# Swin block on one core: the ends before and after the main loop laid out anew

## Chip, cores, metric

One NeuronCore of a Trainium2 chip runs the whole program. The metric is device time in microseconds for one launch; the time of a kernel is the median of its runs.

## The reference

One Swin transformer block in float32 on x of shape 16 x 56 x 56 x 192 (window 7 x 7, shift 3, 6 heads of 32):

```python
xn = layernorm(x, ln1_w, ln1_b)
xs = jnp.roll(xn, shift=(-SHIFT, -SHIFT), axis=(1, 2))       # then cut into windows of 49 tokens
qkv = xw @ qkv_w + qkv_b
attn = softmax(einsum('bhqd,bhkd->bhqk', q, k) * scale)
o = einsum('bhqk,bhkd->bhqd', attn, v) @ proj_w + proj_b     # windows put back, rolled back
x = shortcut + o
h = gelu(layernorm(x, ln2_w, ln2_b) @ mlp_w1 + mlp_b1, approximate=False)
x = x + (h @ mlp_w2 + mlp_b2)
```

## The kernel before

The image rows are cut into 128 groups: one group is a row of 8 windows, 392 tokens, held as 4 blocks of 98 tokens on the partitions. Every large product is made of matmuls on a high part and a low part of both operands (a value rounded to the matmul's type, and what the rounding left), so the weights are split once at the start (`high_weight` on ScalarE, `low_weight` on VectorE) and the activations are split in every group.

The work is one hand-written pipeline over the iterations `body(i, parity)`, written once for each engine. In iteration i the engines attend for group i (scores `s`, values `v`, softmax, transposes of the probabilities `turn_probs`), apply the probabilities of group i - 1 (`pv`), project them (`proj`) and add the residual, and run the MLP of group i - 2 (`transposes2`, `mlp1`, `gelu`, `mlp2`, `turn_result`, store). It also prepares group i + 1 (`transposes1`, `qk`) and normalises and loads group i + 2. The order on an engine is the order of the calls in its `body`, and semaphores alone tie the engines together. `iterations` (line 253) writes iterations 0 to 3 out, runs 4 to 125 as a hardware loop of two bodies each, and writes out 126 to 129; in 128 and 129 nothing attends any more and two MLPs are left.

Names and lines that matter here:

- SyncE (lines 299 to 343) issues the loads of x and of the small vectors, and in `body` the load of group i + 2, once `z1_done` and `xb_done` of group i are there, and the stores.
- ScalarE first issues the loads of all four weights (lines 741 to 747), then waits for `cols_ready` and splits the qkv weights (line 749).
- GpSimd (`pool`): `add_proj_bias` (line 363) makes xb = xin + the projection bias; its first call, for group 0, stands ahead of the loop (line 400). `normalise` (line 276) scales the probabilities, `rstd` makes the reciprocal deviations, `gelu_parts` the low parts of four of the six gelu chunks.
- VectorE: `columns`, `offset_bias`, `stats1`, `apply1`, `low_weight`, then in `body` the scores, row sums, residual, statistics, the low parts and the last sums. `low_weights_1` and `low_weights_2` run in iteration 0, around `low_parts1(1)` (lines 630 to 636). The projection bias `projbv` is made ahead of the loop (line 526).
- TensorE: `offsets` (line 831) multiplies a weight with the layer norm's bias: for qkv ahead of the loop (line 1007), for the MLP's first layer in iteration 0 (line 1052). `proj_offset` is ahead of the loop (line 1018).
- In iterations 128 and 129 the MLPs of groups 126 and 127 follow each other: `transposes2`, `mlp1`, `mlp2`, `turn_result` of one, then of the other.

Of the kernel before, what the change touches and what calls it, by code (L numbers as in the profile page):

```python
# [39 lines left out]
def swin_kernel(nc, x, ln1_w, ln1_b, qkv_w, qkv_b, proj_w, proj_b, ln2_w, ln2_b, mlp_w1, mlp_b1, mlp_w2,  # L40
                mlp_b2, out):
    with ExitStack() as ctx:
# [78 lines left out]
        H = (0, 1, 4, 5, 6, 7)  # L121
        Y = (6, 7)
# [6 lines left out]
        OFFSETS = (7, 7)  # L129
# [62 lines left out]
        def wait(eng, s, per_group, group, k):  # L192

            v = group * per_group + k
            if not isinstance(v, int) or v > 0:
                eng.wait_ge(s, v)

# [55 lines left out]
        def iterations(eng, body, first=4, after=GROUPS - 2):  # L253

            for i in range(first):
                body(i, i % 2)
            with eng.Fori(0, (after - first) // 2) as j:
                body(j * 2 + first, 0)
                body(j * 2 + first + 1, 1)
            for i in range(after, GROUPS + 2):  # L260
                body(i, i % 2)

# [3 lines left out]
        def mixes(i):  # L266
            return not isinstance(i, int) or 1 <= i <= GROUPS
# [27 lines left out]

        block = ctx.enter_context(nc.Block())
# [3 lines left out]
        def _(sp):  # L300
# [19 lines left out]
            row(projb[:, :], proj_b, 0, [[0, PART], [1, C]], projb_loaded)  # L320
# [4 lines left out]
            load_x(0, 1, 1)  # L325

            def body(i, parity):

                if not isinstance(i, int) or i < GROUPS - 2:
                    nxt = i + 2  # L330
                    wait(sp, z1_done, 1, i, 1)
                    wait(sp, xb_done, 1, i, 1)
                    load_x(nxt // ROWS_W, nxt % ROWS_W, parity)
                if feeds(i):
                    prev = i - 2
                    wait(sp, yo_done, 2, prev, 2)
                    for p0, np_, blocks, off, ap in moves(prev // ROWS_W, prev % ROWS_W):
                        sp.dma_start(bass.AP(out.tensor, off, ap), yo[p0:p0 + np_, parity, blocks, :])\
                          .then_inc(stored[parity], 16)

            iterations(sp, body)
            sp.wait_ge(stored[0], 16 * MOVES * (GROUPS // 2))
            sp.wait_ge(stored[1], 16 * MOVES * (GROUPS // 2))
# [4 lines left out]
        def _(pool):  # L348
# [71 lines left out]
            iterations(pool, body)  # L420


        @block.vector
        def _(dve):
# [30 lines left out]
            def low_wide2(grp):  # L455

                wait(dve, zh2_done, 3, grp, 1)
                dve.tensor_tensor(zl2[:, :], ps[:, T2, 0:M], zh2[:, 0, :].bitcast(F32), ALU.subtract)\
                   .then_inc(zl2_done, 1)

            def low_narrow2(grp):

                for odd in range(2):
                    hi, lo = slice(64 * odd, 64 * odd + 64), slice(64 - 64 * odd, 128 - 64 * odd)
                    wait(dve, zh2_done, 3, grp, 2 + odd)
                    last = dve.tensor_tensor(blocks_of(zh2[lo, 1, :], odd), stacked(ps[hi, T2 + 1, 0:M // 2]),
# [25 lines left out]
            def offset_bias(n, added, tiles):  # L492

                dve.wait_ge(bias_mm, n + 1)
                for p, lo, hi, at in tiles:
                    last = dve.tensor_tensor(biasf[0:p, lo:hi], ps[0:p, OFFSETS[n], lo:hi], added[0:p, at:at + hi - lo], ALU.add)
# [11 lines left out]

            columns(0, cols1)
            stats1(0, 0)  # L510
# [4 lines left out]
            low_parts1(0)  # L515
            columns(1, cols2)
            offset_bias(0, bias1, ((128, Q0, QK1 + 1, 0), (B, V1, V1 + 1, V1)))
# [6 lines left out]
            dve.wait_ge(projb_loaded, 16)  # L524
            dve.wait_ge(projb_mm, 1)
            dve.tensor_tensor(projbv[:, :], ps[0:PART, PROJ_OFFSET, 0:C], projb[:, :], ALU.add).then_inc(projb_ready, 1)
# [59 lines left out]

            def row_sums(i, half):
# [6 lines left out]

            def body(i, parity):
                prev = i - 2
                if attends(i):
                    scores(i, 0)
                if mixes(i):

                    wait(dve, oh_ready, 2, i - 1, 2)
                    dve.tensor_tensor(by_window_parity(ol[:, :]), outputs(0), by_window_parity(oh[:, 0, :]).bitcast(F32),
                                      ALU.subtract).then_inc(ol_ready, 1)
                    dve.tensor_tensor(by_window_parity(oh[64:128, 1, :]), outputs(1)[0:64],  # L604
                                      by_window_parity(oh[0:64, 1, :]).bitcast(F32), ALU.subtract).then_inc(ol_ready, 1)
                if attends(i):
                    scores(i, 1)
# [3 lines left out]
                if attends(i):  # L611
                    row_sums(i, 0)
                    row_sums(i, 1)
                    normalise(dve, i, 1)
                if more(i):
                    apply1(i + 1, 1 - parity)
                if mixes(i):

                    wait(dve, xb_done, 1, i - 1, 1)
                    wait(dve, yo_done, 2, i - 3, 2)  # L620
                    wait(dve, z2_done, 1, i - 2, 1)
                    for half in range(2):
                        residual(i - 1, 1 - parity, half)
                    wait(dve, x2_done, 2, i - 1, 2)
                    norm_stats(x2[:, 1 - parity, :, :], st2, mv2, bn2, mv2_done, i - 1)
# [4 lines left out]
                if not mixes(i) and attends(i):  # L630
# [3 lines left out]
                if not mixes(i) and attends(i):  # L634
                    low_weights_2()
                    offset_bias(1, bias2, ((128, HID0, HID0 + KC, 0),))
                if mixes(i):
                    z2_pieces = []
                    for h in range(BLOCKS // 2):
# [443 lines left out]
```

## Time and profile before

| what | value |
|---|---|
| median of 3 runs | 2993.93 us (2991.17 to 2994.59) |
| the profiled execution, its own time | 2994.5 us |
| its span in the profile | 2992.4 us |
| mean granted TensorE clock | 0.992 |
| TensorE busy (matmul) | 2942.3 us, 98% |
| VectorE busy | 2669.3 us, 89% |
| ScalarE busy | 2276.4 us, 76% |
| GpSimd busy | 1434.7 us, 48% |

The span runs from the first to the last instruction of the profiled execution; about 2 us of its own time lie outside it. A line of the chain of waits or of the timeline begins with the start in us from the span's start and the duration in us; PE is TensorE's matmul, PEld its weight load, DVE VectorE, ACT ScalarE, POOL GpSimd, SP SyncE, a q behind a name its instruction queue. L855 is line 855 of the kernel before.

### The profile page before, as it was taken

How to read it: one execution, taken by the hardware profiler on the slowest of the kernel's cores; microseconds unless marked ns; L12 is line 12 of the kernel's file. 1: busy time of each engine (PE TensorE's matmuls, PEld its weight loads, DVE VectorE, ACT ScalarE, POOL GpSimd, SP SyncE). 2: the span in 40 equal slices, each digit the busy share in tenths (PEclk: the TensorE clock that was granted, in tenths of full speed). 3: DMA queues.
4: the chain of work that ended last, by engine and by line, in shares of the span. 5: the costliest groups of instructions: out<-in, count | busy, mean ns of one | idle time of the engine just before them, and what ended most of it. 6: DMA issues, size and time to landing. Idle time of an engine off the chain costs nothing.

```text
span 2992.4 us, 115822 instructions
## 1 busy us (share of the span) xinstructions
PE 2942.3 (98%) x43446; PEld 2873.1 (96%) x43446; DVE 2669.3 (89%) x6802; ACT 2276.4 (76%) x4493; POOL 1434.7 (48%) x1678
## 2 busy tenths in 40 slices
PE   6999999999999999999999999999999999999997
PEld 5999999999999999999999999999999999999997
DVE  5899999999999999999999999999999999999994
ACT  3777777777777777777777777777777777877775
POOL 2445454554544455454444545445444554544452
PEclk8999999999999999999999999999999999999998
DMA  1010011001001000100100010010011001001000
GB/s 48 21 31 26 24 28 29 24 25 31 25 24 30 27 24 26 30 24 24 30 26 24 27 29 24 24 31 25 24 28 28 24 26 30 25 24 30 27 21 17
DMA packets 109325, 79.78 MB, mean 27 GB/s; under 512 B 7294, under 2 KB 108782, under 8 KB 109294
## 3 DMA queue, kind: packets, MB, share of 16 engines
q1 hardware_dynamic: 107682, 77.18, 9.6%
q10 hardware_dynamic: 1612, 2.16, 0.2%
q8 instruction: 22, 0.36, 0.1%
q14 instruction: 9, 0.07, 0.0%
HBM read 40.78 MB, written 38.54 MB: 27 GB/s over the span
## 4 chain that ended last, share of the span: by engine, by line
PE 98%; ACT 1%; DVE 1%; ACTq 1%; issue 0%; DVEq 0%
PE ps L855 35%; PE ps L858 16%; PE ps L962 5%; PE ps L886 5%; PE ps L927 5%; PE ps L928 5%; PE ps L935 5%; PE ps L982 5%; PE ps L936 5%; PE ps L929 5%; PE ps L818 3%; PE ps L826 2%; PE ps L943 2%; PE ps L947 1%; PE ps L828 1%
## 5 line engine op out<-in xcount | busy, mean ns | idle before, releaser
L394 POOL TENSOR_TENSOR gl<-g,gh 128x392 fp32r<-128x392 f32 x512 | 566.9, 1129 | 308.5 <-ACT gh L704 308.5
L855 PE MATMUL ps<-zh,w 128*128 128x392 f32 x3072 | 698.7, 342 | 0.6 <-ACT zh L666 0.6
L855 PEld LDWEIGHTS ps<-zh,w 128*128 128x128 f32 x3072 | 551.4, 188 | 0.8 <-ACT zh L666 0.8
L279 POOL TENSOR_TENSOR prob<-prob,rcp 128x588 f32<-128x588 f32 x128 | 152.0, 1187 | 750.2 <-DVE rcp L593 750.2
L698 ACT ACTIVATE g<-ps,biasf 128x392 f32<-128x392 f32 x768 | 396.9, 592 | 131.0 <-PE ps L855 131.0
L855 PE MATMUL ps<-zh1c,wqkv 128*128 128x392 f32 x1536 | 362.6, 345 | 4.0 <-DVE zh1c L452 4.0
L704 ACT ACTIVATE gh<-g 128x392 fp32r<-128x392 f32 x768 | 355.5, 551 | 0.0
L386 POOL CAST zh<-zh1c 128x392 fp32r<-128x392 f32 x256 | 133.7, 522 | 444.9 <-DVE z L442 428.9
L584 DVE TENSOR_TENSOR gl<-g,gh 128x392 fp32r<-128x392 f32 x256 | 289.2, 1168 | 18.3 <-ACT gh L704 18.3
L858 PE MATMUL ps<-wqkv,zh 128*114 128x192 f32 x2048 | 288.4, 268 | 2.5 <-DVE prob L550 2.0
L855 PEld LDWEIGHTS ps<-zh1c,wqkv 128*128 128x128 f32 x1536 | 281.4, 190 | 5.7 <-issue 4.3
L764 ACT ACTIVATE oh<-ps 128x392 fp32r<-128x392 f32 x128 | 67.9, 531 | 282.8 <-PE ps L982 282.8
L927 PE MATMUL ps<-gh,w2h 128*128 128x392 f32 x768 | 273.1, 356 | 2.1 <-ACT g L698 2.1
L377 POOL TENSOR_TENSOR rs<-ve,mhalf 98x4 f32<-98x4 f32 x256 | 260.2, 1017 | 20.1
L855 PE MATMUL ps<-zl,w 128*128 128x392 f32 x768 | 263.9, 344 | 0.0
L928 PE MATMUL ps<-gh,w2l 128*128 128x392 f32 x768 | 262.0, 341 | 0.0
L935 PE MATMUL ps<-gl,w2h 128*128 128x392 f32 x768 | 261.5, 341 | 0.0
L936 PE MATMUL ps<-gl,w2s 128*128 128x392 f32 x768 | 261.4, 340 | 0.0
L858 PEld LDWEIGHTS ps<-wqkv,zh 128*114 128x114 f32 x2048 | 258.6, 182 | 2.2 <-issue 2.2
L929 PE MATMUL ps<-gh,w2s 128*128 128x392 f32 x768 | 260.2, 339 | 0.0
L858 PE MATMUL ps<-wproj,oh 128*98 128x192 f32 x2048 | 251.5, 253 | 1.6 <-DVE oh L604 1.6
L545 DVE TENSOR_REDUCE mx<-ps 128x12 f32<-128x588 f32 x256 | 197.3, 771 | 55.4 <-PE ps L886 51.4
(111 smaller groups left out, 7556.9 us busy)
## 6 DMA issues: line engine op xcount, KB each, us to landing
xin<-in_x SPq DMA_DIRECT2D x128, 147.0 KB
out<-yo SPq DMA_DIRECT2D x128, 147.0 KB
xin<-in_x SPq DMA_DIRECT2D x128, 71.2 KB
out<-yo SPq DMA_DIRECT2D x128, 71.2 KB
xin<-in_x SPq DMA_DIRECT2D x128, 54.8 KB
out<-yo SPq DMA_DIRECT2D x128, 54.8 KB
xin<-in_x SPq DMA_DIRECT2D x128, 18.8 KB
out<-yo SPq DMA_DIRECT2D x128, 18.8 KB
```

The source lines that it names most:

```text
L377: pool.tensor_tensor(rs[:, :], ve[:, :], mhalf[:, :], ALU.pow).then_inc(rs_done, 1)
L394: pool.tensor_tensor(gl[:, m, :], g[:, m, :], gh[:, m, :].bitcast(F32), ALU.subtract)\
L584: dve.tensor_tensor(gl[:, m, :], g[:, m, :], gh[:, m, :].bitcast(F32), ALU.subtract)\
L698: act.activation(g[:, m, :], ps[:, H[m], 0:M], ACT.Gelu, bias=biasf[:, HID0 + m:HID0 + m + 1])\
L704: act.activation(gh[:, m, :], g[:, m, :], ACT.Copy).then_inc(gh_done, 1)
L855: last = pe.matmul(dst, cols(w, part), act_, start=(n == 0), stop=(n == 4))
L858: last = pe.matmul(dst, act_[:, tokens], cols(w, part), start=(n == 0), stop=(n == 4))
L927: pe.matmul(wide, w2h[:, k, :], gh[:, k, :], start=(k == 0), stop=False)
L928: pe.matmul(wide, w2l[:, k, :], gh[:, k, :], start=False, stop=False)
L929: pe.matmul(narrow, w2s[:, k, :], gh[:, k, :], start=(k == 0), stop=False)
L935: pe.matmul(wide, w2h[:, k, :], gl[:, k, :], start=False, stop=(k == KC - 1))
L936: last = pe.matmul(narrow, w2s[:, k, :], gl[:, k, :], start=False, stop=(k == KC - 1))
```

## The change

The weights of the MLP are loaded from SyncE's queue, behind x of group 1 and the projection bias's vector; ScalarE issues only the qkv and projection weights and then runs one small activation of its own. The qkv offsets are made in two steps: those of q and k ahead of the loop, those of v in iteration 0, and `transposes1(0)` stands ahead of them. `proj_offset`, `proj_bias` and `add_proj_bias(0, 0)` move into iteration 0, on GpSimd behind its `normalise`. The MLP's offsets go in two parts into iterations 0 and 1; the splits of the MLP's weights move from iteration 0 to iteration 1. The hardware loop begins with iteration 2 (its waits are shifted by starting counts, which TensorE's first instructions give to eight semaphores), so that iterations 0, 1, 126 and 127 are written out. Iterations 128 and 129 are replaced by one hand-woven order for the MLPs of groups 126 and 127, in which VectorE and not ScalarE makes the high parts of gelu (`high_gelu`) and the last group uses other PSUM banks.

```diff
+        def iterations(eng, body):
+            for i in range(2):
                 body(i, i % 2)
-            with eng.Fori(0, (after - first) // 2) as j:
+            with eng.Fori(0, (GROUPS - 4) // 2) as j:
+                body(j * 2 + 2, 0)
+                body(j * 2 + 3, 1)
+            for i in range(GROUPS - 2, GROUPS):
                 body(i, i % 2)
...
SyncE
-            row(projb[:, :], proj_b, 0, [[0, PART], [1, C]], projb_loaded)
...
             load_x(0, 1, 1)
+            row(projb[:, :], proj_b, 0, [[0, PART], [1, C]], projb_loaded)
+            load_weight(sp, W1, raw_w1, mlp_w1)
+            sp.dma_start(w2[:, :, :], mlp_w2.rearrange("(k p) n -> p k n", p=128)).then_inc(weight_loaded[W2], 16)
...
GpSimd
-            pool.wait_ge(projb_ready, 1)
-            add_proj_bias(0, 0)
...
                     normalise(pool, i, 0)
+                if starts(i):
+                    pool.wait_ge(projb_ready, 1)
+                    add_proj_bias(0, 0)
...
             iterations(pool, body)
+            rstd(mv2, ve2, rs2, mv2_done, ve2_done, rs2_done, LAST, z2_done)
+            gelu_parts(LAST - 1, range(POOL_GL))
+            gelu_parts(LAST, range(POOL_GL))
...
VectorE
+            def high_gelu(prev):
+                wait(dve, y_done, 1, prev - 1, 1)
+                for m in range(KC):
+                    wait(dve, g_done, KC, prev, m + 1)
+                    dve.tensor_copy(gh[:, m, :], g[:, m, :]).then_inc(gh_done, 1)
...
+                scores(i, 0)
+                if starts(i):
+                    offset_bias(1, bias1, ((128, V0, V0 + 1, V0), (B, V1, V1 + 1, V1)))
...
+                scores(i, 1)
+                if starts(i):
+                    proj_bias()
...
-                if not mixes(i) and attends(i):
+                if first_mix(i):
                     low_weights_1()
                 if more(i):
                     low_parts1(i + 1)
+                if first_mix(i):
                     low_weights_2()
...
             iterations(dve, body)
+            low_wide2(LAST - 1)
+            output_lows(LAST)
+            low_narrow2(LAST - 1)
+            mix(LAST, 1)
+            high_gelu(LAST - 1)
+            apply2(LAST, 1)
+            last_gelu_parts(LAST - 1)
+            low_wide2(LAST)
+            low_narrow2(LAST)
+            narrow_result(LAST - 1)
+            result(LAST - 1, 0)
+            high_gelu(LAST)
+            last_gelu_parts(LAST)
+            narrow_result(LAST)
+            result(LAST, 1)
...
ScalarE
+            def high_output(grp, part):
+                wait(act, proj_done, 2, grp - 1, 2)
+                wait(act, pv_done, 1, grp, 1)
+                rows = slice(0, 128 - 64 * part)
+                act.activation(by_window_parity(oh[rows, part, :]), outputs(part)[rows], ACT.Copy).then_inc(oh_ready, 1)
...
-            load_weight(W1, raw_w1, mlp_w1)
-            act.dma_start(w2[:, :, :], mlp_w2.rearrange("(k p) n -> p k n", p=128)).then_inc(weight_loaded[W2], 16)
+            act.wait_ge(ident_ready, 2)
+            act.activation(spare[:, :], ident[0:1, 0:1], ACT.Exp).then_inc(spare_done, 2)
...
+                    high_output(i - 1, 0)
+                    high_output(i - 1, 1)
...
-                if not mixes(i) and attends(i):
+                if first_mix(i):
                     high_mlp_weights()
...
             iterations(act, body)
+            high_output(LAST, 0)
+            high_wide2(LAST - 1)
+            high_output(LAST, 1)
+            high_narrow2(LAST - 1)
+            for m in range(KC):
+                gelu(LAST - 1, m)
+            high_wide2(LAST)
+            high_narrow2(LAST)
+            narrow_result(LAST - 1)
+            wide_result(LAST - 1)
+            for m in range(KC):
+                gelu(LAST, m)
+            narrow_result(LAST)
+            wide_result(LAST)
...
TensorE
             columns(0, rows1, rows1_loaded, NROWS1)
+            wait(pe, z1_done, 1, 0, 1)
+            transposes1()
             pe.wait_ge(cols_ready, 1)
             pe.wait_ge(weight_loaded[QKV], 16 * LOADS[QKV])
+            offsets(0, raw_qkv, ((Q0, 0, 0, A), (K0, 0, C, A), (QK1, 0, A, B), (QK1, B, C + A, B)))
...
+                s(i)
+                if starts(i):
+                    pe.wait_ge(bias_ready, 1)
+                    offsets(0, raw_qkv, ((V0, 0, 2 * C, A), (V1, 0, 2 * C + A, B)))
...
+                v(i)
+                if starts(i):
+                    pe.wait_ge(weight_loaded[PROJ_W], 16 * LOADS[PROJ_W])
+                    pe.wait_ge(bias_ready, 2)
+                    proj_offset()
+                    pe.wait_ge(weight_loaded[W1], 16 * LOADS[W1])
+                    offsets(1, raw_w1, HIDDEN[:2], done=False)
                 if mixes(i):
                     proj(i - 1)
+                if first_mix(i):
+                    offsets(1, raw_w1, HIDDEN[2:])
...
             iterations(pe, body)
+            pv(LAST)
+            wait(pe, z2_done, 1, LAST - 1, 1)
+            wait(pe, yo_done, 2, LAST - 2, 2)
+            transposes2(LAST - 1)
+            mlp1_begin(LAST - 1)
+            proj(LAST)
+            mlp1_end(LAST - 1)
+            mlp2_high(LAST - 1)
+            wait(pe, z2_done, 1, LAST, 1)
+            wait(pe, x2_done, 2, LAST, 2)
+            transposes2(LAST)
+            mlp2_low(LAST - 1)
+            mlp1_begin(LAST)
+            turn_result(LAST - 1)
+            mlp1_end(LAST)
+            wait(pe, yo_done, 2, LAST - 1, 2)
+            mlp2_high(LAST)
+            mlp2_low(LAST)
+            turn_result(LAST)
```

`mlp1_begin` is passes 0 to 2 of the first four chunks of `mlp1` (12 matmuls), `mlp1_end` the other 18; `mlp2_high` is the 18 matmuls on gh, `mlp2_low` the 12 on gl. `LAST` is 127. The other functions of these names hold what stood in `body` before.

## Rows read from the trace of the kernel before

**Rows 1.** The page, share of the span on the chain that ended last

```profile
PE 98%; ACT 1%; DVE 1%; ACTq 1%; issue 0%; DVEq 0%
```

**Rows 2.** The chain in order of time, two iterations mid-loop: start, us, what

```profile
1511.56 1.15 PE ps L886 x72
...
1518.21 5.41 PE ps L855 x30
...
1534.32 1.15 PE ps L886 x71
```

**Rows 3.** The chain in order of time, iterations 0 to 5

```profile
45.65 5.21 PE ps L855 x15
...
72.44 1.22 PE ps L886 x69
...
96.95 1.67 issue
...
170.91 1.15 PE ps L886 x71
```

**Rows 4.** The page, DMA queues: packets, MB, share of 16 engines

```profile
q8 instruction: 22, 0.36, 0.1%
```

**Rows 5.** Timeline of the start: start, us, what, xcount, idle before and its releaser

```profile
14.76 0.56 PE L835 MATMUL ps<-cols,raw_qkv 128*128 128x1 f32 x2 [2.86 <-DMA raw_qkv<-in_L_conv_qkv_w]
...
16.61 1.28 ACT L727 ACT_TABLE_LOAD   x1 [16.61 <-issue]
...
30.19 1.81 POOL L367 TENSOR_TENSOR xb<-xin,projbv 98x768 f32<-98x768 f32 x1 [5.36 <-DVE projbv L526]
...
32.09 1.88 SPq L312 DMA_DIRECT2D xin<-in_x  x5
...
34.15 1.18 POOL L279 TENSOR_TENSOR prob<-prob,rcp 128x588 f32<-128x588 f32 x1 [0.89 <-DVE rcp L593]
...
38.31 1.14 DVE L429 BATCH_NORM_STATS2 st<-xin 98x6 f32<-98x192 f32 x4 [0.20 <-DMA xin<-in_x]
```

**Rows 6.** The tile of the MLP's raw weight: min/median/max ns, first and last start

```profile
L835 PEld LDWEIGHTS ps<-cols,raw_w x12: 288/333/337, 39.4 to 44.7; 128*128 128x128 f32 x12
```

**Rows 7.** Timeline, VectorE in iterations 0 and 1

```profile
39.85 1.92 DVE L506 SCALAR_TENSOR_TENSOR w<-raw_w,cols,w 128x768 fp32r<-128x768 f32 x2
...
65.78 0.57 DVE L449 TENSOR_TENSOR zl1c<-ps,zh1c 128x392 fp32r<-128x392 f32 x1 [0.28 <-ACT zh1c L659]
```

**Rows 8.** The chain in order of time, iterations 127 to 129

```profile
2920.58 1.15 PE ps L886 x72
...
2945.45 1.08 PE ps L982 x73
...
2983.05 0.58 ACT yn L716
```

**Rows 9.** Timeline of iterations 128 and 129

```profile
2954.92 2.02 ACT L698 ACTIVATE g<-ps,biasf 128x392 f32<-128x392 f32 x4 [4.93 <-PE ps L855]
...
2957.50 3.00 POOL L394 TENSOR_TENSOR gl<-g,gh 128x392 fp32r<-128x392 f32 x3 [15.60 <-ACT gh L704]
...
2960.09 1.31 DVE L584 TENSOR_TENSOR gl<-g,gh 128x392 fp32r<-128x392 f32 x2 [5.49 <-ACT gh L704]
...
2962.36 2.27 DVE L442 TENSOR_SCALAR z<-x,mv,rs 98x192 f32<-98x192 f32 x6 [0.96 <-issue]
```

**Rows 10.** Stretches of the end: busy us by engine, PEclk, DMA share, GB/s

```profile
2950.00:2952.00 2.00, 2.00 (x14) 2.00 (x14) 0.64 (x2) 0.00 (x0) 0.00 (x0) 0.50 0.08 25
```

**Rows 11.** Timeline of one iteration mid-loop, around the projection

```profile
1491.55 0.51 ACT L765 ACTIVATE oh<-ps 64x392 fp32r<-64x392 f32 x1
...
1492.53 0.48 ACT L666 ACTIVATE zh<-ps 128x392 fp32r<-128x392 f32 x1
...
1492.69 0.56 DVE L604 TENSOR_TENSOR oh<-ps,oh 64x392 fp32r<-64x392 f32 x1
...
1493.60 0.34 PE L858 MATMUL ps<-wproj,oh 128*98 128x192 f32 x2
```

More of the change, by code:

```diff
@@ L325, in _, with store @@
             load_x(0, 1, 1)
+            row(projb[:, :], proj_b, 0, [[0, PART], [1, C]], projb_loaded)
+            load_weight(sp, W1, raw_w1, mlp_w1)
+            sp.dma_start(w2[:, :, :], mlp_w2.rearrange("(k p) n -> p k n", p=128)).then_inc(weight_loaded[W2], 16)
+            def store(prev, parity):
+                wait(sp, yo_done, 2, prev, 2)
+                for p0, np_, blocks, off, ap in moves(prev // ROWS_W, prev % ROWS_W):
+                    sp.dma_start(bass.AP(out.tensor, off, ap), yo[p0:p0 + np_, parity, blocks, :])\
+                      .then_inc(stored[parity], 16)
             def body(i, parity):
@@ L334, in body @@
                 if feeds(i):
[L335 to L339, printed above, removed]
+                    store(i - 2, parity)
             iterations(sp, body)
-            sp.wait_ge(stored[0], 16 * MOVES * (GROUPS // 2))
-            sp.wait_ge(stored[1], 16 * MOVES * (GROUPS // 2))
+            store(LAST - 1, 0)
+            store(LAST, 1)
+            wait(sp, stored[0], 16 * MOVES, GROUPS // 2, 0)
+            wait(sp, stored[1], 16 * MOVES, GROUPS // 2, 0)
         @block.gpsimd
@@ L617, in body @@
                 if mixes(i):
[L619 to L625, printed above, removed]
+                    mix(i - 1, 1 - parity)
                 if more(i + 1):
@@ L899, in s, with chunk, mlp1_begin @@
                 last.then_inc(s_done, 1)
-            def mlp1(prev):
-                def chunk(m, passes, waits={}):
-                    return project(ps[:, H[m], 0:M], zh2, zl2, w1, lambda w, part: w[:, part, 128 * m:128 * m + 128],
-                                   passes=passes, waits=waits)
-                first = range(4)
+            def chunk(prev, m, passes, waits={}):
+                return project(ps[:, h_banks(prev)[m], 0:M], zh2, zl2, w1, lambda w, part: w[:, part, 128 * m:128 * m + 128],
+                               passes=passes, waits=waits)
+            def mlp1_begin(prev):
                 wait(pe, zh2_done, 3, prev, 1)
-                for m in first:
+                for m in range(4):
                     if m == 0 and attends(prev + 2):
@@ L1049, in body @@
                     transposes1()
-                if not mixes(i) and attends(i):
-                    pe.wait_ge(weight_loaded[W1], 16 * LOADS[W1])
-                    offsets(1, raw_w1, [(HID0 + k, 0, 128 * k, 128) for k in range(KC)])
                 if feeds(i):
-                    mlp2(prev)
+                    mlp2_high(prev)
+                    mlp2_low(prev)
                 if more(i):
```

219 lines of the change are left out of this document (115 added, 104 removed).

## The prediction

> **What bounds it now.** I read the page first: the chain that ended last is TensorE's for 98% of the span [rows 1]. Then the chain in the middle of the loop: the scores of two neighbouring iterations start 22.76 us apart, filled by matmuls one behind the other, 30 of 392 columns in 5.41 us, 0.18 us each [rows 2]. The change takes no matmul out of an iteration, so the loop's 22.76 us should stay, and what can move lies at the two ends. There I read the chain again, in order of time, and the timeline for what each wait was for. Iteration 2 starts its scores at 72.44 us, iteration 6 at 170.91 [rows 3]; iteration 127 starts at 2920.58 and its last piece of attention, the products with the values, at 2945.45; the last result leaves the last MLP's matmuls at 2983.05 [rows 8]. So there are three terms: up to iteration 2, the first passes through code, and the end behind 2945.45.
>
> **Term 1, up to iteration 2.** The qkv weights have landed at 14.76, where TensorE ends a wait of 2.86 us for them. ScalarE cannot split them before 17.89: it is still issuing the loads of the MLP's weights, and its table load starts at 16.61 and takes 1.28 [rows 5]. The change takes those three loads off ScalarE's queue and loads the table early, so the split starts at 14.7: 3.2 us earlier. Scores, values and the first softmax follow at the same distance. The q and k offsets alone are shorter than all six, and the v offsets fall into iteration 0 between the scores and the first softmax piece, where TensorE waits for VectorE: nothing. The three loads are now on SyncE's queue, ahead of the load of group 2; that one was issued at 32.09 [rows 5], so they have some 18 us from the end of the load of group 1 to be issued and landed, and I cost this at nothing. If that cover were gone, TensorE would stand at the MLP's offsets.
>
> Something else is late instead. The load of group 2 waits for xb of group 0, which GpSimd made at 30.19 in 1.81 us, ahead of its first scaling of probabilities (34.15, 1.18 us) [rows 5]. Now it stands behind that scaling, and on VectorE the row sums before the scaling stand behind `proj_bias`, which waits for TensorE's v and projection offset. The scaling would start at 34.15 - 3.2 = 31.0 at the earliest; with the wait for the offset I count 32.7 (an estimate). Then xb ends 1.18 + 1.81 = 3.0 later, at 34.0 to 35.7 instead of 32.0. The load then took from 32.09 to 38.31, 6.2 us, and VectorE's statistics waited the last 0.20 for it [rows 5]. So group 2 is there at 40.2 to 41.9. Queued behind these statistics on VectorE are the low parts of group 1, for which TensorE's qk(1) waits: statistics 1.5 (38.31 to the next instruction at 39.85), two low parts of 0.57 [rows 5, 7], together 2.7 with the handovers, so qk(1) starts at 43.0 to 44.7. Before it started at 45.65 [rows 3], since TensorE first made twelve pairs of offset products, 39.4 to 45.6 [rows 6]. The gain is 0.9 to 2.6; I take 0.9, because the queues do put the offset first. In both kernels TensorE has idled before and qk(1) runs at the lower clock (15 matmuls in 5.21 us [rows 3]), so its length stays.
>
> In iteration 1 the split of the MLP's first weight (1.92 us) now stands between statistics and low parts of group 2 on VectorE, where only 0.28 us was idle: +1.6 [rows 7]. The second split comes behind those low parts, under the time of qk(2); ScalarE's four splits lie where it waits for the probabilities; the other offsets, about 2 to 4 us, where TensorE waits for the softmax. All three at nothing; without that cover 0.5 each. Term 1: -0.9 + 1.6 = **+0.7**, between -3.2 (all of the early start kept, the split hidden) and +2.5.
>
> **Term 2, first passes.** Iterations 2 to 5 took 170.91 - 72.44 = 98.47 us, 7.4 more than four of 22.76; one of their stalls, 1.67 us in iteration 3 in which TensorE waits for nothing that is profiled, stands in [rows 3]. Iteration 127 took 2945.45 - 2920.58 = 24.87, 2.1 more [rows 8]; 126 took no longer than the loop's. All six run code for the first time, and only 22 packets fetch it in the whole run, against 61 rounds of the loop [rows 4], so I read these as waits for instructions, in first passes alone. Afterwards such passes are iterations 2, 3, 126 and 127: two fewer. Mean excess (7.4 + 2.1) / 6 = 1.6; 6.4 in place of 9.5: **-3.1**. Which pass stalls depends on where the fetched pieces end, which no row shows. From all as in iteration 3 (about 4.8 each) to none that is +9.7 to -9.5; I keep +2 to -7.
>
> **Term 3, the end.** Before, from 2945.45 to the first copy out of the last MLP, 2983.05: 37.6 us [rows 8]. Now, counted from 2945.45: the values' products 1.1, the transposes 0.7, high copies 0.5 and a low part 0.57 bring the third matmul of `mlp1_begin` to 3.0. The granted clock falls to 0.50, the lower level, in 2950 to 2952 [rows 10], behind a thin stretch which the new order shares; so ten matmuls at 0.35 (15 took 5.21 at that level [rows 3]) to 6.5, `proj` 1.9 to 8.4, `mlp1_end` 18 x 0.18 to 11.6, the last gelu to 12.3 (2.02 for four [rows 9]), `mlp2_high` 18 x 0.18 to 15.5. VectorE meanwhile: residual to 9.0, statistics to 10.5, the six new copies to 13.9, z in 2.27 to 16.2 [rows 9], so `transposes2(127)` ends at 16.9: TensorE stands for 0.7. `mlp2_low` to 19.1, `mlp1_begin` 21.2, `turn_result` 21.9, `mlp1_end` 25.1, last gelu 25.8, `mlp2_high` 29.0, `mlp2_low` 31.2, copy out at 31.4. Term 3: 31.4 - 37.6 = **-6.2**; the copy out, the transposes, the last sums and the store behind it are the same. The table loads of iterations 128 and 129 that fall away lay in ScalarE's waits for TensorE (4.93 us idle ahead of gelu [rows 9]): nothing.
>
> The copy from gelu to its high part is new on VectorE. I price it as the subtraction of the same 392 elements, 0.57 [rows 7]; nothing bounds it below but zero, at which z would start at 12.3 in place of 13.9, 0.7 of it on the path. Beside GpSimd's gl (3.00 for three) two of VectorE's own took 1.31 in place of 1.14 and six z 2.27 [rows 9]. The Trainium skill (VectorE: DVE Perf Modes, "Mode 2×_2P — use both read ports for one tensor") has such copies of fp32 run at two elements a cycle; by that the copy is about 0.25 us (estimate from that page) and term 3 is -6.9, the time 2984.6.
>
> **Sum.** +0.7 - 3.1 - 6.2 = -8.6. The profiled execution took 2994.5 and would take 2985.9; the median is 0.6 lower, so 2993.93 - 8.6 = **2985.3**.
>
> **Rivals.** A measurement of this kernel can tell about 0.2%, 6 us, from no change; so faster means below 2987.9.
>
> (a) The early start is kept: group 2 lands before VectorE needs it and the split is hidden. For: the weights' landing is plain. Against: the queue order on GpSimd. Term 1 becomes -3.2: 2981.4. Chance 0.12.
>
> (b) The first passes stall as often as before although they are fewer: each of the four as the average of iterations 3 to 5 (2.5) or worse, with the clock falling behind a stall. Term 2 becomes +0.5 to +2: about 2989.5. For: the stall in 127 stays where it was. Chance 0.22.
>
> (c) VectorE's copies and GpSimd's gl shut each other out. For: the slower gl and z beside each other [rows 9]. A copy then waits out a gl of 1.0, four of them in each group; of that 0.5 to 1 reaches TensorE per group, since `mlp2_high` takes a copy only every 0.53: +1.5, 2986.8. Chance 0.2. The Trainium skill (SBUF — State Buffer, "SBUF: two separate sides") has this as its rule: VectorE in a two-port mode and GpSimd hold one shared port pair as an exclusive lock, each for its whole instruction.
>
> (d) Slower: the loop grows. `high_output` makes ScalarE wait twice more between the two output copies, 122 times. Mid-loop the second copy starts at 1491.55, VectorE's dependent low part ends at 1493.25 and TensorE's projection starts at 1493.60 [rows 11]: 0.35 us of slack. What exceeds it counts 122 times; from 0.07 us over it the gain is gone, from 0.12 it is slower by 0.2%; at 0.15 it is 3003.6. Against: 0.98 us after that copy two more instructions have begun with three waits between [rows 11], as fast as ScalarE works. Chance 0.04.
>
> **How the numbers follow.** The forecast as reckoned has 0.42. Its own spread is about 4 us either way, from the bounds of terms 1 and 2. Faster by over 0.2%: nine tenths of 0.42, all of (a), two thirds of (c), a sixth of (b), together 0.67; slower 0.04; the rest, 0.29, within. The range reaches from (a) with term 2 a little better, 2979, to (b) with a poor term 1, 2991.5.
>
> **What would show it.** Right: in the new profile ScalarE's first split near 14.7; VectorE's statistics of group 2 waiting for a load, issued near 35.7; scores of iteration 2 near 73; between iterations 2 and 6 fewer than 7.4 us over the loop's pace; 22.7 us an iteration; and 31 us from the last values' products to the last copy out. Wrong: iteration 2 before 71 or past 75 (term 1), new stalls of TensorE in 2, 3 or 127 with the lower clock behind them (term 2), TensorE waiting for gh or z in the end (term 3), a longer loop iteration (d).

## The result and the profile after

The changed kernel takes **2984.36 us** (median of 6 runs, 2981.27 to 2986.5) against 2993.92: ratio 0.997, 95% interval 0.9959 to 0.998. One of the six runs behind the 2993.92 took 3725.34 us; the ratio goes without it. The profiled execution took 2986.28 us, its span 2984.1. Line numbers of `s`, `pv` and the copy out are now L972, L1073 and L798. By stages, from the start of the scores:

| stage | before | after | difference | forecast |
|---|---|---|---|---|
| start to scores of iteration 2 | 72.44 | 75.06 | +2.6 | +0.7 |
| iterations 2 to 5 | 98.40 | 92.15 | -6.3 | (term 2) |
| 120 iterations from 6 on | 22.724 each | 22.710 each | -1.7 | 0 |
| iterations 126 and 127, to the values' products of 127 | 47.6 | 50.35 | +2.7 | -3.1 with 2 to 5 |
| from there to the last copy out | 37.60 | 31.92 | -5.7 | -6.2 |

The rounded steps add up to -8.4; the spans differ by 8.3. On the page, the DMA queue that fetches code (packets, MB, share), and the share of the span on the chain that ended last, to be set against [rows 4] and [rows 1]:

```profile
q8 instruction: 17, 0.28, 0.0%
...
PE 97%; DVE 1%; issue 1%; DMA 1%; ACT 0%; POOL 0%; ACTq 0%; SPq 0%; DVEq 0%; POOLq 0%
```

DMA is new on the chain, and the chain in order of time says where (start, us, what), against [rows 3]:

```profile
25.70 8.78 issue
34.52 1.18 POOL prob L297
35.70 2.31 POOL xb L399
...
39.65 4.47 DMA xin<-in_x
44.14 1.15 DVE st L465 x4
...
46.96 5.25 PE ps L941 x15
...
52.73 1.35 PE ps L972 x72
...
66.98 1.83 DVE w L542 x2
...
75.06 1.22 PE ps L972 x72
```

In words: everything up to qk(1) (the 15 matmuls at 46.96) now hangs on GpSimd's scaling of the probabilities, then on xb, then on the load of group 2. The timeline of the start, against [rows 5], shows what the scaling waited for (the last row from a narrower window, with two of z's pieces):

```profile
14.38 1.83 ACT L809 ACTIVATE wqkv<-raw_qkv,cols 128x256 fp32r<-128x256 f32 x5 [8.50 <-DMA raw_qkv<-in_L_conv_qkv_w]
...
31.61 0.85 PE L928 MATMUL ps<-raw_proj,biasf 128*98 128x192 f32 x2
...
33.14 0.36 DVE L564 TENSOR_TENSOR projbv<-ps,projb 98x192 f32<-98x192 f32 x1 [2.92 <-PE ps L929]
...
34.52 1.18 POOL L297 TENSOR_TENSOR prob<-prob,rcp 128x588 f32<-128x588 f32 x1 [8.81 <-DVE rcp L638]
...
35.66 2.34 POOL L399 TENSOR_TENSOR xb<-xin,projbv 98x768 f32<-98x768 f32 x1
...
36.25 2.16 DVE L478 TENSOR_SCALAR z<-xin,mv,rs 98x192 f32<-98x192 f32 x2
```

The split starts early, as forecast. But VectorE stands 2.92 us in `proj_bias`, its row sums queued behind, until TensorE has made v(0) and the offset; and most of v(0) runs at the lower clock, 0.53 of full on average (busy us by engine, PEclk, DMA share, GB/s):

```profile
29.00:32.00 3.00, 3.00 (x19) 2.91 (x17) 1.19 (x2) 0.56 (x2) 0.00 (x0) 0.53 0.03 10
```

The chain in iterations 126 and 127 (against [rows 8]) has a stall of TensorE in each. After the first, the 40 products of `v` and the projection (L944) take 6.37 us in place of 3.78, at a granted clock of 0.58:

```profile
2894.39 1.71 issue
...
2897.92 6.37 PE ps L944 x40
...
2922.78 1.26 issue
...
2924.59 3.78 PE ps L944 x40
...
2942.85 1.06 PE ps L1073 x74
```

The timeline of the end (against [rows 9]), the second row from a window that shows the fourth copy alone:

```profile
2951.86 6.03 DVE L630 CAST gh<-g 128x392 fp32r<-128x392 f32 x6
...
2952.66 3.84 DVE L630 CAST gh<-g 128x392 fp32r<-128x392 f32 x1
...
2953.30 2.98 POOL L426 TENSOR_TENSOR gl<-g,gh 128x392 fp32r<-128x392 f32 x3
...
2956.55 0.45 PE L1014 MATMUL ps<-gh,w2h 128*128 128x392 f32 x1 [1.10 <-DVE gh L630]
...
2957.80 1.62 DVE L478 TENSOR_SCALAR z<-x,mv,rs 98x192 f32<-98x192 f32 x6
```

One copy took 3.84 us and ended 0.2 us behind GpSimd's three subtractions; TensorE waited for it, and z came late. By the profile the copy began 0.64 us before the first of them, which no row explains. And the clock did not fall here, against [rows 10]:

```profile
2948.00:2952.00 4.00, 4.00 (x33) 4.00 (x33) 2.69 (x11) 1.89 (x4) 0.00 (x0) 1.00 0.03 10
```

### The profile page after: what moved, and what is told of

It reads as the page before. It is cut to its first block, busy times and chain, and to the rows that moved or that the text cites. A ratio compares the mean times of both kernels' runs of the same rounds, so it can differ in the third digit from the quotient of the medians.

```text
span 2984.1 us, 116983 instructions
## 1 busy us (share of the span) xinstructions
PE 2935.4 (98%) x43446; PEld 2865.3 (96%) x43446; DVE 2680.2 (90%) x6816; ACT 2266.7 (76%) x4472; POOL 1435.0 (48%) x1678
## 4 chain that ended last, share of the span: by engine, by line
PE 97%; DVE 1%; issue 1%; DMA 1%; ACT 0%; POOL 0%; ACTq 0%; SPq 0%; DVEq 0%; POOLq 0%
PE ps L941 35%; PE ps L944 16%; PE ps L1053 5%; PE ps L972 5%; PE ps L1014 5%; PE ps L1026 5%; PE ps L1073 5%; PE ps L1027 5%; PE ps L1016 5%; PE ps L1015 5%; PE ps L903 3%; PE ps L911 2%; PE ps L1034 2%; PE ps L1038 1%; PE ps L913 1%
## 5 line engine op out<-in xcount | busy, mean ns | idle before, releaser
L752 ACT ACTIVATE oh<-ps 128x392 fp32r<-128x392 f32 (+1 forms) x256 | 118.9, 521 | 279.1 <-PE ps L1073 279.1
L944 PE MATMUL ps<-wqkv,zh 128*114 128x192 f32 x2048 | 288.0, 268 | 0.9 <-DVE prob L588 0.9
L944 PEld LDWEIGHTS ps<-wqkv,zh 128*114 128x114 f32 x2048 | 258.5, 182 | 1.0 <-issue 1.0
L944 PE MATMUL ps<-wproj,oh 128*98 128x192 f32 x2048 | 250.1, 252 | 0.0
```

Source lines behind the costliest of these rows:

```text
L944: last = pe.matmul(dst, act_[:, tokens], cols(w, part), start=(n == 0), stop=(n == 4))
```

## Experiments

Each kernel is the changed kernel with the edit shown; the edits are shortened, and semaphore counts that shift with a move are left out. The time is the median, with the ratio to the kernel before and its 95% interval. Stages are read from the profile, since most edits are worth 1 to 3 us, and one kernel's runs spread over 3 to 11.

**The start.** *Loads of the MLP's weights back on ScalarE's queue.*

```diff
-            load_weight(sp, W1, raw_w1, mlp_w1)       # SyncE
-            sp.dma_start(w2[:, :, :], ...).then_inc(weight_loaded[W2], 16)
...
+            load_weight(act, W1, raw_w1, mlp_w1)      # ScalarE
+            act.dma_start(w2[:, :, :], ...).then_inc(weight_loaded[W2], 16)
             act.wait_ge(ident_ready, 2)
```

> Undoes one part alone: the three loads of the MLP's weights go back to ScalarE's queue, ahead of its table load. By the forecast's working their issue costs ScalarE 3.2 us ahead of the first split, so the split starts at 17.6 us in place of 14.38, the scores of iteration 0 at 28.9 in place of 25.73, and all of it follows up to iteration 2 (78.2 in place of 75.06), since the load of group 2 hangs on the chain that starts there. Rival (the load of group 2 sets iteration 1, and with three loads fewer ahead of it on SyncE it is there as early as before): scores of iteration 0 come later but iteration 2 starts at 75 to 76. Time 2987.5 by the first, 2985 by the rival.

Scores of iteration 0 at 30.27 us, of iteration 2 at 80.12; 2985.01 us, 0.9975 (0.9963 to 0.9986). ScalarE's queue is busy with issues until 17.4 and the table load follows, so the split starts at 18.93: 4.5 later. The whole of it reaches iteration 2 (+5.1). So the early split came from moving the loads, as forecast, and it is worth more than the 3.2 reckoned.

*Offsets, projection bias and xb of group 0 ahead of the loop, as before.*

```diff
+            pool.wait_ge(projb_ready, 1)          # GpSimd, ahead of the loop
+            add_proj_bias(0, 0)
...
+            proj_bias()                           # VectorE, ahead of the loop
...
+            offsets(0, raw_qkv, (Q0, K0, V0, QK1, QK1, V1))   # TensorE, shortened
...
+            proj_offset()                         # TensorE, behind qk(0)
...                                               # the same calls are taken out of iteration 0
```

> Undoes one part alone: the v offsets, the projection's offset and bias, and xb of group 0 go back ahead of the loop; the MLP's loads stay on SyncE's queue, and all else stays. Load theory (in the changed kernel everything up to iteration 2 hangs on xb of group 0, which now stands behind v(0), the offset, VectorE's sum and GpSimd's scaling): the load of group 2 is issued at 28 to 30 us in place of 38.1, VectorE's statistics of group 2 wait for no load, TensorE makes qk(1) at about 42 in place of 46.96 and iteration 2's scores start at about 70 in place of 75.06. Scores of iteration 0 come 1 to 2 us later than 25.73, behind two more offsets. Rival (the load is hidden anyway: the longer chain of offsets on TensorE and VectorE sets qk(1), as in the kernel before): qk(1) at 45 or later and iteration 2's scores at 73 or more. Iterations 2 to 6 and the end stay but for the place of fetched pieces. Time 2979.5 by the first, 2983 by the rival.

Iteration 2 starts at **65.34** us, 9.7 earlier; 2974.58 us, 0.9937 (0.9921 to 0.9954). The timeline:

```profile
25.56 0.35 DVE L563 TENSOR_TENSOR projbv<-ps,projb 98x192 f32<-98x192 f32 x1
...
26.00 1.81 POOL L399 TENSOR_TENSOR xb<-xin,projbv 98x768 f32<-98x768 f32 x1 [5.38 <-DVE projbv L563]
...
27.90 16.24 SPq L337 DMA_DIRECT2D xin<-in_x  x10
...
34.23 1.14 DVE L464 BATCH_NORM_STATS2 st<-xin 98x6 f32<-98x192 f32 x4 [0.32 <-DMA xin<-in_x]
```

The offset's sum is there 7.6 us earlier, since ahead of the loop it lies where TensorE waits for q anyway; the load goes out at 27.90, and the statistics wait 0.32 us. The rival (the load hidden anyway) falls. Of the 9.7 us, 0.7 is not the edit's: the qkv weights landed earlier in this run, and the split started at 13.69 in place of 14.38. Counted from the split, the move cost 9.0 us.

*Only xb ahead of the scaling, in iteration 0.*

```diff
-                if attends(i):
-                    normalise(pool, i, 0)
                 if starts(i):
                     pool.wait_ge(projb_ready, 1)
                     add_proj_bias(0, 0)
+                if attends(i):
+                    normalise(pool, i, 0)
```

> Only the order on GpSimd in iteration 0 is changed: xb of group 0 ahead of the scaling of probabilities. Load theory (the load of group 2 hangs on xb, and VectorE's statistics and the low parts for qk(1) hang on the load): the load is issued near 35.6 us in place of 38.1, statistics near 41.7 in place of 44.14, qk(1) near 44.5 in place of 46.96, scores of iteration 2 near 72.5 in place of 75.06. Rival (z and the scaling are the later of the two for qk(1) or for the rest of iteration 0): the load comes earlier, but the scaling later by 1.8 us delays the values' products, and scores of iteration 2 stay at 75 or come later. Time 2982 by the first, 2984.4 or more by the rival.

```profile
34.10 1.80 POOL L399 TENSOR_TENSOR xb<-xin,projbv 98x768 f32<-98x768 f32 x1 [7.93 <-DVE projbv L564]
```

The load goes out at 35.99 in place of 38.09, qk(1) starts at 45.13 in place of 46.96, iteration 2 at 73.72; 2981.48 us, 0.9963 (0.995 to 0.9975). So the order on GpSimd is worth 1.3 us, or 1.8 counted from the split, which started 0.5 later here (14.85). The rest of the 9.0 is, by the rows, the late offset and v(0)'s lower clock; no run moves the offset alone. Alone, xb takes 1.80, not the 2.34 it took beside z.

*Only the v offsets ahead of the loop.*

```diff
+            offsets(0, raw_qkv, (Q0, K0, V0, QK1, QK1, V1))   # shortened
...
-                    offsets(0, raw_qkv, (V0, V1))             # iteration 0
```

> Only the v offsets (and their bias) go back ahead of the loop; projection offset, its bias and xb of group 0 stay in iteration 0. In the run with all of them ahead, the last of twelve small offset products ended at 18.7 us, under the split of the qkv weights (its last piece 17.97), so they cost nothing there. Offset theory (v offsets were on the path in iteration 0): TensorE's v(0) starts 1 to 1.5 us earlier behind the scores, and group 2's load is issued at 36.5 us in place of 38.1, iteration 2's scores at 73.5. Rival (v(0) waits for VectorE's first subtraction, so the v offsets filled an idle stretch, and only the projection's offset and the order on GpSimd cost): v(0) starts at the same distance from the scores (2.7 us), iteration 2's scores at 74.5 to 75.5. If the clock stays low in v(0), that is the lower level behind the thin stretch ahead of it and belongs to neither.

```profile
27.39 0.67 PE L942 MATMUL ps<-wqkv,zh 128*114 128x192 f32 x2 [1.46 <-DVE prob L588]
```

v(0) starts 2.66 us behind the scores, as in the changed kernel, and TensorE stands 1.46 us where the offsets were; iteration 2 at 75.19; 2983.04 us, 0.9962 (0.9947 to 0.9977). So the v offsets fill a stretch in which TensorE waits anyway, as the forecast had it. That they cost nothing in either place is not quite shown: the split started 0.9 earlier here (13.52), and the gain was lost again because all of v(0) ran at the lower clock (0.50, 3.8 us).

*Low parts of group 2 ahead of the split, iteration 1.*

```diff
-                if first_mix(i):
-                    low_weights_1()
                 if more(i):
                     low_parts1(i + 1)
                 if first_mix(i):
+                    low_weights_1()
                     low_weights_2()
```

> Only VectorE's order in iteration 1 is changed: the low parts of group 2 ahead of the split of the MLP's first weight. Theory (the split of 1.92 us delays qk(2) by about 1.6): scores of iteration 1 to scores of iteration 2 take about 20.7 us in place of 22.33, and what comes behind stays, since the second split already lies under qk(2) and the first is wanted only by the MLP. Rival (something else ends the wait of qk(2) next, or the split is then late for the first MLP): 22.3 stays, or the gain comes back as a wait ahead of the first MLP products. Time 2982.8 against 2984.4.

Iteration 1 to 2: 20.71 us in place of 22.33, the 1.6 forecast. Of it 0.99 goes to a stall of TensorE among the scores of iteration 2 (75.40 in the chain, "issue"), which was not there before; 2982.5 us, 0.9969 (0.9957 to 0.998).

**First passes.** *The loop from iteration 4 again.*

```diff
-            for i in range(2):
+            for i in range(4):
                 body(i, i % 2)
-            with eng.Fori(0, (GROUPS - 4) // 2) as j:
+            with eng.Fori(0, (GROUPS - 6) // 2) as j:
```

> Undoes the loop's start alone: iterations 0 to 3 written out, the loop from 4. First-pass theory (a stall belongs to each first pass through code): iterations 2 to 5 are four first passes again and take 94 to 98 us from scores to scores, in place of 92.15 (91.0 would be the loop's pace): 2 to 6 us more, and from 6 on 22.71 an iteration. Rival (the stalls in iterations 2 to 5 came from the MLP's offsets and splits, which now lie in iterations 0 and 1): 92 stays. Iteration 126 took 27.75 with a stall of 1.71 us; where its code now ends on other boundaries, the stall may go or move, which would show that the place of the code decides. Time 2985 to 2990 by the first theory, 2984 by the rival.

Its chain, two of iterations 2 to 5 and their stalls:

```profile
98.78 1.15 PE ps L972 x72
100.46 1.72 issue
...
124.90 1.15 PE ps L972 x84
126.89 1.97 issue
```

Iterations 2 to 5 take 99.12 us: 7.0 more than in the changed kernel, 0.7 more than before. Iteration 126 takes 22.74, its stall gone, and 126 and 127 together 45.99 in place of 50.35. So by these stages the early start of the loop is worth 2.6 us net. 2988.81 us, 0.999 (0.998 to 0.9999). Both halves of the first theory hold: first passes stall, and the place of the code says which.

The trace also dates the packets that fetch code, and the stalls go with them. The page of this run counts 22 again, that of the changed kernel 17, and in the latter none falls between 113 and 2893 us, while the loop runs. In the changed kernel one comes 1.1 us behind the first score of 126 and one 1.4 us behind that of 127, each about 1 us ahead of the stall. Where 126 does not stall (the kernel before, this run, the padded best version below) its packet comes 1.9 to 2.1 us behind the first score, when the products of `s` and `pv` are nearly done. Not every packet brings a stall.

*96 empty instructions ahead of TensorE's program, then 110 in the best version below, each raising a spent semaphore.*

```diff
             pe.wait_ge(ident_ready, 2)
+            for _ in range(96):
+                pe.nop(nofuse=True)
```

> 96 empty instructions are put at the head of TensorE's program, where it idles for ten microseconds; nothing else is changed. Theory (where a fetched piece of code ends decides which first pass stalls): the stall of 1.71 us in iteration 126 with the slow matmuls behind it, 27.75 us in place of 22.71, moves to another pass or goes; iterations 2 to 5 (92.15 us) and 127 change by up to 2 us each, and nothing changes in the loop or from the last values' products on. Rival (126 is slow because of its place behind the loop): 126 stays at 27 to 28. Time 2980 to 2986 by the theory, 2984.4 by the rival.

Iteration 126 takes 24.99 us, with a stall of 2.00 in the same place and no slow products behind it; 127 takes 24.76, with a stall of 1.83 and 5.44 us for the 40 products behind it. Together 49.75 against 50.35. No stall moved; 2982.75 us, 0.9964 (0.995 to 0.9978). Nothing shows that the 96 instructions reached the chip: the page counts 116984 instructions against 116983, and the first product of TensorE is no later (9.65 us against 10.43). So this run says nothing on the place of code; it is in effect a repeat of the changed kernel.

> The same as the run before it, with 110 empty instructions at the head of TensorE's program that each raise a semaphore which nobody waits for any more; the 96 of an earlier run raised none, and the fetches of code stayed at the same distance from the scores, so they may not have reached the chip. Theory (where a fetched piece ends decides which pass stalls): the fetch in iteration 126 that comes 1.1 us behind its first score, in the middle of scores and values' products, moves by 0.5 us or more against them; iterations 126 and 127 together, 50.3 us in the changed kernel against 45.4 at the loop's pace, change by over 1.5 us either way. Rival (the stall belongs to the exit from the loop, wherever pieces end): fetch at the same distance, the two iterations at 49 to 51 as in the run before it. Time: 2966 to 2972 against 2970.

These did: the page counts 110 more than in the best version (117091 against 116981), and TensorE's first product comes at 19.34 us in place of 10.08; iteration 2 starts at 75.35 in place of 64.87. The stall moves:

```profile
2895.32 1.15 PE ps L972 x72
2896.47 1.06 PE ps L1073 x73
...
2898.19 3.81 PE ps L944 x40
...
2919.76 1.54 issue
...
2923.50 6.04 PE ps L944 x40
```

126 runs at the loop's pace (22.74), 127 has the stall and the slow products, and iteration 2 a stall of 2.12 us. 126 and 127 together take 48.70 us, 48.72 without the padding; 2980.76 us, 0.9959 (0.9945 to 0.9973). Moving the stalls gained nothing there.

**The end.** *GpSimd's low halves of gelu(126) behind all copies, then behind z of 127 as well.*

```diff
+            wait(pool, gh_done, KC, LAST - 1, KC)     # first run
+            wait(pool, z2_done, 1, LAST, 1)           # second run, in its place
             gelu_parts(LAST - 1, range(POOL_GL))
```

> Only GpSimd's first three low halves of gelu(126) are held until VectorE has made all six high copies. Port theory (the copy that took 3.84 us stood still because GpSimd's three subtractions ran back to back beside it): the six copies run as the first three did, 0.27 us apart, the group takes about 1.6 us in place of 6.03, z of 127 starts about 2 us earlier, and from the last values' products to the last copy out it takes about 30 us in place of 31.92. The price is that GpSimd's three start 1 to 2 us later, under work of TensorE. Rival (the copy stood still for another reason, an instruction fetch or a semaphore of ScalarE): a copy of over 2 us stays in the group and the end stays at 31.9. All stages ahead of 2942 us stay. Time: about 2982.5 by the port theory, 2984.4 by the rival.

The groups of VectorE's instructions from 2948 to 2956 us (busy us, mean ns of one, idle before), then GpSimd's in the timeline:

```profile
L479 DVE TENSOR_SCALAR z<-x,mv,rs 98x192 f32<-98x192 f32 (+2 forms) x6 | 4.5, 823 | 0.0
L631 DVE CAST gh<-g 128x392 fp32r<-128x392 f32 x6 | 1.8, 352 | 0.3 <-ACT g L781 0.3
```

```profile
2950.78 4.07 POOL L426 TENSOR_TENSOR gl<-g,gh 128x392 fp32r<-128x392 f32 x4 [0.68 <-DVE gh L631]
```

The copies take 1.8 us in place of 6.0; the wait has moved to z, 4.5 in place of 1.6, beside GpSimd's four. The end takes 30.89 us, not 30; 2982.8 us, 0.9967 (0.9956 to 0.9979).

> In the run that held GpSimd's low halves of gelu(126) behind the six copies, the copies took 1.8 us in place of 6.03, but z of 127 then took 4.54 us in place of 1.62, beside GpSimd's four subtractions, and TensorE waited 1.39 us for it; from the last values' products to the last copy out it took 30.89 us in place of 31.92. Here GpSimd waits for z as well. Port theory (a copy or z with both operands in SBUF stands still while GpSimd works): copies and z are both short (1.8 and 1.6 us), the transposes of 127 start right behind the high products, 1.4 us earlier than in that run; GpSimd's subtractions then come late for the low products, one each 1.0 us against 0.36 of TensorE, which gives back 0.8. So about 30.3 us. Rival (z was slow for another reason, such as its late start or a wait for the inverse deviations): z stays over 3 us and the end stays near 30.9. Time about 2982 by the first, 2983 by the rival.

z is short again (1.63), but TensorE now waits for GpSimd three times, and the end takes 31.16 us, not 30.3: the give-back was under-reckoned (1.7, not 0.8). 2980.4 us, 0.996 (0.9946 to 0.9974).

*Best version: offsets, projection bias and xb of group 0 ahead of the loop, low parts of group 2 ahead of the split, and two of GpSimd's four given to VectorE.*

```diff
-            gelu_parts(LAST - 1, range(POOL_GL))      # GpSimd
+            wait(pool, z2_done, 1, LAST, 1)
+            gelu_parts(LAST - 1, range(2))
...
+            for m in range(2, POOL_GL):               # VectorE, behind its own two
+                dve.tensor_tensor(gl[:, m, :], g[:, m, :], gh[:, m, :].bitcast(F32), ALU.subtract)\
+                   .then_inc(gl_done, 1)
...
-            mlp2_low(LAST - 1)                        # TensorE
+            mlp2_low(LAST - 1, (4, 5, 0, 1, 2, 3))
```

> Three parts together: offsets, projection bias and xb of group 0 ahead of the loop (that run alone began iteration 2 at 65.34 us in place of 75.06); VectorE's low parts of group 2 ahead of the split of the MLP's first weight (alone 1.6 us less from iteration 1 to 2); and at the end GpSimd's low halves of gelu(126) behind z of 127, two of its four given to VectorE and wanted last by TensorE. In the run in which GpSimd waited for z, copies and z were short (1.8 and 1.6 us) but TensorE then waited 0.35 us three times for GpSimd's subtractions of 1.0 us each, and the end stayed at 31.2 us. Port theory: VectorE's four subtractions of 0.52 us run beside GpSimd's two without loss, for one operand path is not shared as in the copies, TensorE waits for none, and from the last values' products to the last copy out it takes 29.3 us. Iteration 2 begins near 63.8. Time: 2984.4 - 9.9 - 1.6 - 2.7, about 2970, less or more by up to 2 for the first passes. Rival (the parts overlap, or VectorE's subtractions stand still beside GpSimd's): iteration 2 at 65 or the end over 30.5; 2972 to 2974.

```profile
2942.80 2.73 POOL L426 TENSOR_TENSOR gl<-g,gh 128x392 fp32r<-128x392 f32 x1 [2.23 <-DVE z L478]
```

Now GpSimd is the one that stands: its first subtraction (1.0 alone) takes 2.73, beside four of VectorE at full pace (1.04 for two); so, against the theory, the two do not run side by side without loss. The end takes 30.53 us, not 29.3; iteration 2 starts at 64.87, not 63.8. **2972.55 us, 0.993 (0.9917 to 0.9944).**

*The same start, all six on VectorE, none on GpSimd.*

```diff
-            gelu_parts(LAST - 1, range(POOL_GL))      # GpSimd
...
+            wait(dve, gh_done, KC, LAST - 1, KC)      # VectorE
+            for m in range(POOL_GL):
+                dve.tensor_tensor(gl[:, m, :], g[:, m, :], gh[:, m, :].bitcast(F32), ALU.subtract)\
+                   .then_inc(gl_done, 1)
```

> As the run of three parts together, but VectorE makes all six low halves of gelu(126) behind z of 127, and GpSimd none. In that run copies and z were short, but GpSimd's first subtraction, started beside VectorE's four (0.52 us each, no longer than alone), ended only behind them: two took 3.69 us where two alone take 2.0, and TensorE waited for them; from the last values' products to the last copy out it took 30.6 us where 29.3 had been expected. Port theory (whichever engine holds the operands' path, the other stands still for a whole instruction or more): with GpSimd out of it VectorE's six take 3.1 us from 12.5 us behind the values' products on, each of TensorE's six pairs of low products (0.36 us, from 14.6 us on) finds its operand ready, and the end takes 29.2 to 29.5 us. Rival (TensorE's pairs wait for six subtractions in a row on VectorE, or the low part of z of 127 queued behind them comes late): 30.3 or more. Time: 2972.55 less 1.2, about 2971.3, or 2972.5.

```profile
L711 DVE TENSOR_TENSOR gl<-g,gh 128x392 fp32r<-128x392 f32 x4 | 2.0, 563 | 0.0
```

The end takes **29.31 us**, as the port theory had it: 2.6 less than in the changed kernel. The time, 2976.3 us, 0.9936 (0.9922 to 0.9949), cannot be told from the last one's by the ratios: in this profile the loop ran at 22.725 us an iteration against 22.702, which is 2.8 us over 120, and iteration 2 started at 67.29 against 64.87, since v(0) ran at the lower clock (0.56, 3.8 us against 2.23 at 1.00). The edit touches neither. Counted from the split, iteration 2 comes 2.8 us later than in the best version, so the 9.0 us that this start gave above are some 6 where v(0) falls to the lower clock. By the end's stage it would be the faster; by the runs that stays open.

## Why the prediction came out as it did

The time came out within 1 us of the forecast, and part of that is luck: term 1 missed by +1.9 us, and the loop, put at nothing, gave -1.7 back. Two of the signs of being wrong that the prediction names were seen, iteration 2 past 75 (75.06) and TensorE waiting for gh and z at the end.

**Term 1 was mis-sized: +2.6, not +0.7.** The mechanism was the one written down (xb behind the scaling, the load behind xb, qk(1) behind the statistics). The early split came (14.38), and the split in iteration 1 cost its 1.6 (measured by undoing it). The step that failed is "with the wait for the offset I count 32.7": the scaling started at 34.52, because the row sums stood on VectorE behind `proj_bias`, which waited for v(0) and the offset, and v(0) took 3.2 us, most of it at the lower clock. With all offsets ahead v(0) took 2.23 at full clock, but 3.8 in the run with all six subtractions on VectorE, which has the same start; so the order of the offsets alone does not set the clock there. Then xb took 2.34, not 1.81, beside z on VectorE, and qk(1) started at 46.96, 2.3 past the end of the forecast span. The larger miss is of judgement: the move was costed against the kernel before, where TensorE's offsets hid the load, so it looked like a small loss of an early start. Undoing it gave 9.0 us, counted from the split, or some 6 in the run with the lower clock. Rival (a), the early start kept, did not happen; with the move undone iteration 2 starts at 65.34, 7.1 earlier than before, where (a) had 3.2.

**Term 2 held in its sum: -3.5 against -3.1.** That stalls belong to first passes is shown by the loop put back to iteration 4, and the dates of the code packets fit the reading as waits for instructions. Their shares were not foreseen: 2 to 5 lost almost all of theirs, 126 took 5.0 more than the loop's pace. Rival (b) happened in 126 and not in the sum.

**Term 3: -5.7 against -6.2, errors that nearly cancel.** The forecast let ten matmuls of `mlp1_begin` run at the lower clock, behind a thin stretch that the new order was to share. It does not: in the 3 us behind the values' products TensorE was busy for 2.35 us (2943.9 to 2946.9), before for 1.43 (2946.5 to 2949.5), and the clock stayed at 1.00, worth some 1.7 us (an estimate, ten times 0.35 - 0.18). Copies cost 0.27 to 0.3 each where nothing held them, not 0.57. Against these two gains stands rival (c), which is what happened: taking GpSimd out of VectorE's way shortens the end by 2.6 us, where (c) had priced it at 1.5 with a chance of 0.2. It should have been part of the forecast, since [rows 9] showed z and gl slow beside each other.

The Trainium skill (VectorE: DVE Perf Modes, "Mode 2×_2P — use both read ports for one tensor") has such a copy of fp32 make two results a cycle, from which the prediction estimated 0.25 us. The trace agrees nearly (1.8 us for six, and five in 1.43, in the run that held GpSimd back).

On the port the Trainium skill (SBUF — State Buffer, "SBUF: two separate sides") has the lock held for one whole instruction, while the other engine blocks. The trace agrees that one engine stands while the other works, in both directions, but here the waiting engine stood through several in a row: a copy through three subtractions (3.84 us), one of GpSimd's through VectorE's four (2.73). The measurement decides: reckon with the whole train of the other engine, not with one instruction of it.

**Rival (d) did not happen**: 22.710 us an iteration, 22.724 before. The 1.7 us that the table gives to it is no finding: variants with the same loop ran at 22.700 to 22.725.

## What to carry to other kernels

Cost a moved step against the schedule that the change makes, not against the one that it leaves: a load hidden before is the bound as soon as the work that hid it is gone, and a small sum that waits for TensorE blocks all that is queued behind it. Where VectorE works from SBUF to SBUF beside GpSimd, try giving the whole stretch to one of them: that took 2.6 us off the end here, while moving GpSimd's work behind a wait took off 0.8 to 1.0 and chose the next victim. Fewer written-out iterations mean fewer first passes, but which of them stalls is set by where the code lies.

## What was not expected of the hardware

A stall of 1 to 2 us in the dense small products of `s` and `pv` can be followed by the lower clock, which costs more than the stall: the 40 products of `v` and `proj` took 6.37 and 6.04 us behind stalls of 1.71 and 1.54, but 3.78 and 3.79 behind stalls of 1.26 and 2.00. The length of the stall does not decide: in another run a stall of 2.00 in 126 was followed by 5.42. What does stays open. The place was steadier: in all eleven profiles whose loop starts at 2, without the 110 instructions, the stall of 126 came 1.9 us behind its first score, 1.3 to 2.0 us long. And issuing three more loads of weights ahead of its split held ScalarE until that split started 4.5 us later (18.93 against 14.38), more than the 3.2 us that the kernel before suggested.
